# Interleaved convolution taps of 38 columns in two transfers, and a pixel ring moved by groups of blocks

## The edit

The high and low taps of a channel become one line in DRAM, in which each of 64 columns has 40 values of the high half and then 40 of the low. A channel's taps are loaded in two transfers, each for the partitions of 8 of the 16 pixel columns and each of only the 38 columns (31 + 7) that hold taps; the rest of the buffers is set to zero once by GpSimd, in the first stage. The ring is moved in four groups of 31 blocks of 32 bytes (992 bytes each) in place of one run of 151 or 167 blocks; the blanks between are set to zero once. The loads of the experts' weights are spread over five channels, and their splitting starts at channel 36.

```diff
-STEP = TR + KL + 1
+TALL = TR + KL + 1
+STEP = 2 * TALL
+TAP_COLS = 8
 RUN = 3 * TC * STEP
-LINE = RUN + (TC - 1) * STEP + TR
+LINE = (4 * TC) * STEP
-RING_BLOCKS = 3 * GROUP + (CBLOCKS - 1) * BLOCK_ROW + RBLOCKS
-RING_RUN = (RING_BLOCKS + 2 * BLOCK_ROW) * B
+GROUP_BLOCKS = (CBLOCKS - 1) * BLOCK_ROW + RBLOCKS
+RING_RUN = (4 * GROUP + BLOCK_ROW) * B
@@ load_taps
-    for half in range(2):
-        eng.dma_start(taps[c % RING][:, half, :], bass.AP(lines.tensor, lines.offset + (half * C + c) * LINE,
-                                                          [[STEP, TC], [1, TR], [1, RUN]])).then_inc(t_loaded[c % RING], 16)
+    for k in range(TC // TAP_COLS):
+        first = TC - (k + 1) * TAP_COLS + 1
+        filled = slice(first * STEP, (first + KL + TAP_COLS - 1) * STEP)
+        at = lines.offset + c * LINE + (k * TAP_COLS + first) * STEP
+        eng.dma_start(taps[c % RING][k * TAP_COLS * TR:(k + 1) * TAP_COLS * TR, filled],
+                      bass.AP(lines.tensor, at, [[STEP, TAP_COLS], [1, TR], [1, filled.stop - filled.start]])).then_inc(t_loaded[c % RING], 16)
@@ norm_statistics
-            sp.wait_ge(lines_stored, 48)
+            sp.wait_ge(lines_stored, 32)
+            sp.wait_ge(taps_cleared, RING)
             load_taps(sp, lines, channel_buffers, 0)
...
-                if n == LINES_STORED:
-                    act.wait_ge(hi_made, 1)
-                    act.dma_start(lines[0], line_hi[:]).then_inc(lines_stored, 16)
                 if n == LINES_STORED + 2:
                     act.wait_ge(lo_made, 1)
-                    act.dma_start(lines[1], line_lo[:]).then_inc(lines_stored, 16)
+                    act.dma_start(lines, line[:]).then_inc(lines_stored, 16)
...
             pool.memset(tile_x[:], 0.0).then_inc(tiles_set, 1)
+            for t in taps_of_ring:
+                pool.memset(t[:], 0.0).then_inc(taps_cleared, 1)
@@ convolve
-        EXPERTS_LOADED, EXPERTS_HALVED = 20, 32
+        EXPERTS_LOADED, EXPERTS_HALVED = (17, 19, 21, 23, 25), 36
...
-            whole = taps[c % RING][:, half, :]
+            whole = taps[c % RING][:, half * TALL:]
...
-            eng.dma_start(bass.AP(ring_x[:].tensor, ring_x[:].offset + to[0] * per_to + n % RING * RING_RUN + to_block * B,
-                                  [[to[1] * per_to, count], [1, length * B]]),
+            eng.dma_start(bass.AP(ring_x[:].tensor, ring_x[:].offset + to[0] * per_to + n % RING * RING_RUN + BLOCK_ROW * B,
+                                  [[to[1] * per_to, count], [GROUP * B, 4], [1, GROUP_BLOCKS * B]]),
                           bass.AP(source[:].tensor, source[:].offset + first * per + at + from_block * B,
-                                  [[step * per, count], [1, length * B]])).then_inc(x_moved[n % RING], 16)
+                                  [[step * per, count], [GROUP * B, 4], [1, GROUP_BLOCKS * B]])).then_inc(x_moved[n % RING], 16)
...
+            sp.wait_ge(ring_cleared, 2)
...
+            pool.memset(ring_x[:, :, 0:BLOCK_ROW * B], 0.0).then_inc(ring_cleared, 1)
+            between = ring_x[:, :, (GROUP - 1) * B:]
+            pool.memset(bass.AP(between.tensor, between.offset, [list(between.ap[0]), [RING_RUN, RING], [GROUP * B, 4], [1, (BLOCK_ROW + 1) * B]]),
+                        0.0).then_inc(ring_cleared, 1)
```

More of the change, by code:

```diff
@@ L177, in norm_statistics @@
         ws = sb("p1_ws", [C // 2, 2, KS, KS])
-        line_hi = sb("p1_line_hi", [C, LINE], F16)
-        line_lo = sb("p1_line_lo", [C, LINE], F16)
+        line = sb("p1_line", [C, LINE], F16)
         small_line = sb("p1_small_line", [C // 2, EDGE_ROWS, SMALL_COLS, TR, 2, 2], F16)
@@ L195, in norm_statistics @@
         ffn, attention = (prepare(nc, ctx) for prepare in (prepare_ffn, prepare_attention))
+        taps_cleared, taps_of_ring = sem("p1_taps_cleared"), channel_buffers[1]
         block = ctx.enter_context(nc.Block())
@@ L252, in _ @@
             act.activation(pix_mean[:], total[:, 0:COLS], ACT.Copy, scale=1.0 / C).then_inc(mean_made, 1)
-            act.wait_ge(cleared, 3)
+            act.wait_ge(cleared, 2)
             act.activation(root[:], eps[:], ACT.Sqrt).then_inc(root_loaded, 1)
@@ L287, in _ @@
             dve.memset(total_sq[:], 0.0).then_inc(sums_cleared, 1)
-            for t in (line_hi, line_lo):
-                dve.memset(t[:], 0.0).then_inc(cleared, 1)
+            dve.memset(line[:], 0.0).then_inc(cleared, 1)
             dve.memset(eps[:], LNC_EPS).then_inc(cleared, 1)
@@ L293, in lines_high @@
             def lines_high(dve):
-                dve.wait_ge(cleared, 3)
+                dve.wait_ge(cleared, 2)
                 dve.wait_ge(w_loaded, 32)
-                dve.tensor_scalar(taps_of(line_hi, LARGE_AT, STEP, KL), wl[:], W_SCALE, None, ALU.mult).then_inc(hi_made, 1)
+                dve.tensor_scalar(taps_of(line, LARGE_AT, STEP, KL), wl[:], W_SCALE, None, ALU.mult).then_inc(hi_made, 1)
             def lines_low(dve):
                 dve.wait_ge(hi_made, 1)
-                dve.scalar_tensor_tensor(taps_of(line_lo, LARGE_AT, STEP, KL), wl[:], W_SCALE, taps_of(line_hi, LARGE_AT, STEP, KL),
+                dve.scalar_tensor_tensor(taps_of(line, LARGE_AT + TALL, STEP, KL), wl[:], W_SCALE, taps_of(line, LARGE_AT, STEP, KL),
                                          ALU.mult, ALU.subtract).then_inc(lo_made, 1)
@@ L389, in convolve @@
         placed, last_squares_summed = sem("p2_biases_placed"), sem("p2_last_squares_summed")
-        params_loaded, average_made, tile_mask_made, eps_set, sums_cleared = (
-            sem(f"p2_{n}") for n in ("params", "average_made", "tile_mask_made", "eps_set", "sums_cleared"))
+        params_loaded, average_made, tile_mask_made, eps_set, sums_cleared, ring_cleared = (
+            sem(f"p2_{n}") for n in ("params", "average_made", "tile_mask_made", "eps_set", "sums_cleared", "ring_cleared"))
         x1_loaded = [sem(f"p2_x1_loaded{u}") for u in range(2)]
@@ L435, in spread_to, with shifted @@
             return matrices[:, c % 2, half].rearrange("p a b (c r) -> p a (b c) r", r=TR)
-        def shifted(eng, n, to, source, first, count, step, from_block, to_block, length):
+        def shifted(eng, n, to, source, first, count, step, from_block):
             per_to = RING * RING_RUN
@@ L454, in edges_moved @@
                     shifted(eng, n, (side * SIDE + EDGE * EDGE + row, EDGE), tile_x, first + row, TC, TR,
-                            LEAD - BLOCK_ROW + down, 0, RING_BLOCKS + 2 * BLOCK_ROW)
+                            LEAD + down)
             for side, first, right in ((0, (TC - EDGE) * TR, 1), (1, 0, -1)):
                 shifted(eng, n, (2 * SIDE + side * EDGE * TR, 1), tile_x, first, EDGE * TR, 1,
-                        LEAD + BLOCK_ROW * right, BLOCK_ROW, RING_BLOCKS)
+                        LEAD + BLOCK_ROW * right)
         def corners_moved(eng, n):
@@ L465, in corners_moved @@
                 for to, first, right in ((side * SIDE, edge + (TC - EDGE) * EDGE, 1), (edge + TC * EDGE, edge, -1)):
-                    shifted(eng, n, (to, 1), ring_x, first, EDGE * EDGE, 1, BLOCK_ROW + BLOCK_ROW * right, BLOCK_ROW, RING_BLOCKS)
+                    shifted(eng, n, (to, 1), ring_x, first, EDGE * EDGE, 1, BLOCK_ROW + BLOCK_ROW * right)
         @block.sync
@@ L480, in load_rest @@
                     sp.dma_start(x1[:, n * X1_CHUNK:(n + 1) * X1_CHUNK, :], x_own[n]).then_inc(x1_loaded[n % 2], 16)
-                if c == EXPERTS_LOADED:
-                    experts.load(sp)
+                if c in EXPERTS_LOADED:
+                    experts.load(sp, EXPERTS_LOADED.index(c))
                 if c in BIASES_PLACED:
@@ L1820, in moe_weights, with load @@
         sem(f"m0_{n}") for n in ("loaded", "scaled", "halved", "step", "drawn"))
-    def load(sp):
-        for e in range(EXPERTS):
+    def load(sp, e):
+        if e < EXPERTS:
             sp.dma_start(first[0:C, e * HID:(e + 1) * HID], w1[e]).then_inc(loaded, 16)
@@ L1826, in load @@
             sp.dma_start(bias2[:, e:e + 1], b2[e].rearrange("(n o) -> n o", o=1)).then_inc(loaded, 16)
+            return
         sp.dma_start(first[C:BIASED, :], b1.rearrange("(o e) n -> o (e n)", o=1).broadcast_to([2, EXPERTS * HID])).then_inc(loaded, 16)
@@ L2265, in program @@
     dram = lambda name, shape, dt=F32: nc.dram_tensor(name, shape, dt).ap()
-    lines = dram("lines", (2, C, LINE), F16)
+    lines = dram("lines", (C, LINE), F16)
     small_lines = dram("small_lines", (C // 2, SMALL_LINE), F16)
@@ L2298, in program @@
         channel_buffers = (right("x_c", [PIX, PLACES, 2, COLS], F32),
-                           [right(f"taps{u}", [PIX, 2, RUN], F16) for u in range(RING)],
+                           [right(f"taps{u}", [PIX, RUN], F16) for u in range(RING)],
                            [right(f"small_taps{u}", [PIX, 2, PIX * PARTS_OF_PAIR], F16) for u in range(SMALL_RING)],
```

## The computation

```python
def _dw_conv_bn(x, w, gamma, beta):          # w: (96, 1, k, k), "same" padding, one filter per channel
    y = conv_general_dilated(x, w, (1, 1), padding=((p, p), (p, p)), feature_group_count=C)
    return (y - mean(y, (0, 2, 3))) * rsqrt(var(y, (0, 2, 3)) + EPS) * gamma + beta

x = x + _dw_conv_bn(_ln_c(x), w_large, ...) + _dw_conv_bn(_ln_c(x), w_small, ...)    # k = 31 and k = 5
t = t + ffn(_ln_t(t))                         # binarized weights, quantized activations
x = x + window_attention(_ln_c(x))            # 7 x 7 windows
t = t + mixture_of_experts(_ln_t(t))          # 4 experts, 2 kept
```

## Baseline

| | |
|---|---|
| measured, median of 3 runs | 1680.32 us (1675.71 to 1707.78) |
| profiled execution: its own time, its span | 1684.87 us, 1683.1 us (core 2; the cores 1659.2 to 1683.1) |
| TensorE matmul / VectorE / ScalarE / GpSimd busy | 87% / 74% / 62% / 28% of the span |
| mean granted clock of TensorE, core 2 | 0.944 |
| first stage, 0 to 110 us | DMA engines busy 95% and more, 234 to 255 GB/s |
| convolution, 110 to 870 us | see the rows below |
| the rest, 870 to 1683 us | DMA engines busy 6%, TensorE 703.5 us |
| queue of SyncE and others (q1) | 49756 packets, 106.37 MB, 26.6% of 16 engines' span |
| queue of ScalarE (q10) | 28038 packets, 95.50 MB, 25.6% of 16 engines' span |

### One profiled run, no edit

One profiled execution on the slowest core, in us unless ns is written; L12 is line 12 of the kernel. 1 busy time (PEld: TensorE's weight loads), 2 busy tenths in 40 slices (PEclk: granted clock), 3 DMA queues, 4 the chain that ended last, 5 costly groups with the idle time before them and its releaser, 6 DMA issues. The chain is left out here.

```text
span 1683.1 us, 33594 instructions; the slowest of 8 cores (1659.2 to 1683.1 us)
## 1 busy us (share of the span) xinstructions
PE 1467.5 (87%) x12114; PEld 983.1 (58%) x12114; DVE 1246.7 (74%) x2647; ACT 1046.5 (62%) x1643; POOL 463.3 (28%) x612
## 2 busy tenths in 40 slices
PE   5857989799899899899986879977989886799998
PEld 2325667576666577667664535535666664466665
DVE  6865667577676577667646988978999995488888
ACT  3534555455555465555544648956888885688886
POOL 5000221212222122212226831102555554111110
PEclk9988999899999999999997989987999997599999
DMA  9998999999999999999960000000000000011212
GB/s 249 249 218 193 206 225 224 211 214 224 208 222 202 215 229 232 213 226 229 210 134 1 1 1 1 1 1 2 3 3 3 3 2 2 16 55 55 55 55 59
DMA packets 77958, 204.01 MB, mean 121 GB/s; under 512 B 17204, under 2 KB 36344, under 8 KB 77618
## 3 DMA queue, kind: packets, MB, share of 16 engines
q1 hardware_dynamic: 49756, 106.37, 26.6%
q10 hardware_dynamic: 28038, 95.50, 25.6%
HBM read 169.38 MB, written 4.89 MB: 104 GB/s over the span
## 5 line engine op out<-in xcount | busy, mean ns | idle before, releaser
L538 PE MATMUL p_large<-tile_x,p_matrices 128*128 128x240 f16 (+5 forms) x1440 | 430.6, 299 | 13.5 <-DVE p_matrices L684 13.5
L539 PE MATMUL p_large<-tile_x,p_matrices 128*128 128x240 f16 (+5 forms) x1440 | 430.4, 299 | 0.0
L540 PE MATMUL p_large<-tile_x,p_matrices 128*128 128x240 f16 (+5 forms) x1440 | 429.4, 298 | 0.0
L511 POOL TENSOR_TENSOR x<-x,p_small_part 128x336 f32<-128x336 f32 x47 | 43.1, 917 | 582.8 <-ACT p_small_part L648 582.8
L599 ACT ACTIVATE p_matrices<-taps 128x1920 f16<-128x1920 f16 x96 | 172.4, 1796 | 28.5 <-issue 28.5
L538 PEld LDWEIGHTS p_large<-tile_x,p_matrices 128*128 128x128 f16 x1440 | 147.0, 102 | 69.0 <-ACT p_matrices L599 14.2
L692 DVE BATCH_NORM_STATS2 p_part<-p_y 128x6 f32<-128x448 f32 x96 | 60.2, 627 | 170.6 <-PE p_means L578 89.1
L539 PEld LDWEIGHTS p_large<-tile_x,p_matrices 128*128 128x128 f16 x1440 | 142.3, 99 | 55.0 <-issue 3.9
L540 PEld LDWEIGHTS p_large<-tile_x,p_matrices 128*128 128x128 f16 x1440 | 142.4, 99 | 51.7 <-issue 5.0
L1790 POOL TENSOR_TENSOR a_p_lo<-a_p_f,a_p_hi 128x384 f16<-128x384 f32 x128 | 114.3, 914 | 120.3 <-ACT a_p_f L1641 119.6
L621 ACT ACTIVATE p_y<-p_large 128x336 f32<-128x336 f32 x96 | 42.4, 442 | 148.1 <-PE p_large L540 148.1
(11 more groups left out here) (354 smaller groups left out, 4019.0 us busy)
## 6 DMA issues: line engine op xcount, KB each, us to landing
taps<-lines ACTq DMA_DIRECT2D x186, 480.0 KB, 9.0
x_c<-in_x_tile SPq DMA_DIRECT2D x48, 448.0 KB, 9.0
p_ring_x<-tile_x SPq DMA_DIRECT2D x192, 83.5 KB
m_gates<-gates SPq DMA_DIRECT2D x16, 588.0 KB, 4.9
p_x_in<-in_x_tile SPq DMA_DIRECT2D x20, 448.0 KB, 8.3
x<-in_x_own SPq DMA_DIRECT2D x12, 672.0 KB, 10.4
p_ring_x<-tile_x SPq DMA_DIRECT2D x96, 75.5 KB
p_x_in<-in_x_tile SPq DMA_DIRECT2D x20, 336.0 KB, 9.8
```

The source lines that it names most:

```text
L538: pe.matmul(out, t_hi, hi, start=first, stop=False)
L539: pe.matmul(out, t_hi, lo, start=False, stop=False)
L540: return pe.matmul(out, t_lo, hi, start=False, stop=last)
```

## Measured

Slower: a run takes 6.5% more time than it did.

The changed kernel took 1789.73 us (median of 4 runs, 1786.25 to 1834.56) beside 1681.56 us for the kernel before in the same runs. The ratio is 1.0649, with a 95% interval from 1.0603 to 1.0694: slower by 6.5%, where 1641 us was forecast. One of the four runs of each kernel (1834.56 and 1707.78 us) was a slow one, as happens now and then with any kernel on all 8 cores, and the ratio leaves both out.

What follows compares the result with a forecast made beforehand. The prediction took DMA and TensorE together to bound the convolution; with less DMA load, TensorE would become the limit and about 40 of 62.8 us of waits come back, giving 1641 us, between 1615 and 1680.

Steps and rivals of the forecast that it cites:

- What bounds the kernel: Convolution: DMA engines busy 97% and TensorE 91 to 96% in the steady stretch, so both together hold it.
- all standing before the small kernel: TensorE before the small kernel's first product: 54.1 us in 18 waits plus 8.7 us, all 62.8 us taken as late DMA.
- Two readings: Convolution: a pair of channels is 103 matmuls; all 62.8 us of standing before the small kernel is late DMA.
- The bytes: Convolution DMA: taps 1920 to 1520 KB, ring 561 to 434 KB per pair, 16% less; 15.0 us falls to about 12.6.
- 1 us for short packets: Ring moves: perhaps 1 us more per pair for 448 packets of 992 bytes in place of 112 long ones.
- The step that failed: Convolution: DMA's 12.6 us per pair, plus perhaps 1 us, is below TensorE's 14.4 us, so TensorE becomes the limit.
- The gain: Waits before the small kernel: some two thirds of 62.8 us come back, about 40 us.
- a lower clock: Convolution: the rest of the 62.8 us stays as edge and corner latency or goes to a busier TensorE's lower clock.
- The rival that was named: Ring moves: short packets arrive later beside 6 KB tap packets, waits grow 1 us per pair, about 1715 us; slower 0.08.
- GpSimd's zeroing: First stage: the new zeroing lies beside the loads, where GpSimd has time.
- the spreading of the experts' loads: Experts' weight loads: spreading them removes one burst; no size given.

## Looking back

### Why the prediction was wrong: half of the DMA engines

**The main cause.** The change made a channel's taps two transfers of 8 pixel columns each, so that the outermost dimension on the DRAM side went from 16 to 8, and with it each transfer from 16 DMA engines to 8. All taps, 192 transfers of 64 rows of 6080 bytes (74.7 MB), then went through the same 8 engines. By the times of the packets in the trace, these carried 2 x 5.59 us of taps per pair of channels and about 6.46 us of everything else, 17.6 us (an estimate that takes everything else as spread evenly over 16 engines), and the period was 17.84 us, against 15.84 before. With as many bytes, rows and data packets and only the outer dimension back at 16, the kernel took 1616.57 us in place of 1789.73 (this run read other bytes of the line, so its taps are not the right ones). With the outer dimension at 8 in the kernel before, nothing else changed but which bytes are read, it took 1865.63 us (one run) in place of 1682.62. With right taps again, the changed kernel with a channel's taps in one transfer of 128 partitions and outer dimension 16, 21% more bytes, took 1683.23 us.

The Trainium skill has this rule in "DMA: Bandwidth & Descriptors", section "Why a DMA increments its semaphore by 16 and not by 1": the engines of a transfer are the largest number up to 16 that divides the slowest dimension, other than 1, of both access patterns, and they are the lowest-numbered ones. The traces agree on the number: by the packets of 4 bytes that a transfer leaves, one for each engine, it was 8 for 64 partitions and 8 columns and for 128 and 8, and 16 for 64 and 16 and for 128 and 16 (186 transfers of taps leave 1488 packets more at 16 than at 8). That the two transfers of a channel share one set of 8 shows in the packets of their queue in flight at once, more than 8 for only 3% of the time, against 58% before; which engines they were the trace does not show.

**What bounds the kernel.** The prediction had the DMA and TensorE both near their limit in the convolution, at 97% and 91 to 96%, and all standing before the small kernel as late DMA. That was right: with the outer dimension at 16 and the load of the DMA 16% lighter than before, that wait fell from 62.8 to 11.9 us and TensorE was busy 99 to 100% of the time from 400 to 800 us. Two readings were slightly off. A pair is 104 matmuls in the profile's count and not 103, which moves the periods by 1%, and TensorE also stood 13.5 us once for tap matrices that VectorE spreads, before as after the change.

**The bytes.** The prediction had the DMA's load fall from 15.0 to 12.6 us per pair, plus 1 us for short packets. The bytes fell as said, and the 1 us did not come: 448 ring packets of 992 bytes at 81 ns are 2.3 us per pair over 16 engines, where the long ones were 2.5. With the outer dimension at 16 the load was 5.98 + 6.78 = 12.8 us.

**The step that failed** is the next one, "That is below TensorE's 14.4 us, so TensorE becomes the limit": it took the use of all 16 engines for granted and divided the load by 16. On the 8 engines that the changed kernel uses for taps the load was 17.6 us, and that is above 14.4.

**The gain.** About 40 us was forecast, from two thirds of the wait. With the outer dimension at 16 it was 1683.59 - 1616.57 = 67 us, with taps that are not the right ones. 50.9 us of it are waits, and 18.7 us are TensorE's busy time (1467.5 to 1448.8), since its clock rose to 1.00 where the prediction had some of the gain lost to a lower clock.

**The loss, in parts.** The stand before the small kernel grew by 81.5 us (62.8 to 144.3), and TensorE's busy time by 22.9 us as its clock went from 0.97 to 0.99 down to 0.91 to 0.93; the span grew by 102.9 us.

**The rival that was named.** The prediction gave slower, at 1715 us, for the case that ring packets of 992 bytes take turns with tap packets of 6080 bytes and come late. The side was right and the mechanism was not: with the ring moved in long runs again the changed kernel took 1805.38 us, no less. Where taps ran on 16 engines, in one transfer per channel, the ring in groups made the kernel 27 us faster (1683.23 against 1710.22 us). The sum that gave 1715 us does not come out either: 1 us for each of the 48 pairs would make some 1728 us and not 1715.

**The rest.** GpSimd's zeroing cost nothing that can be seen: the first 110 us hold the same 178 matmuls as before, with 31.3 us of GpSimd in place of 21.6. What the spreading of the experts' loads is worth was not tried.

### What to carry to other kernels

When a transfer is cut or reshaped, work out its load per DMA engine, not per chip: look at the outermost dimension on both sides, and count the closing 4-byte packets in the queue's record to see on how many engines it ran. Here a DMA share near two thirds, with transfers that landed later, was the mark of some engines that were full beside others with time to spare. And before an experiment's time is believed, read in its trace that the edit acted: dimensions that form one regular walk may be joined before they reach the chip.

### What the runs showed of the hardware

- A share of the DMA of 0.67 can be a DMA that holds the kernel: by the sum of packet times, 8 engines at 17.6 of 17.84 us and the other 8 at 6.46.
- Tap packets were faster when fewer were in flight. One of 6080 bytes took 348 ns on 8 engines and 420 ns on 16; one of 3840 bytes took 203 and 273 ns. Half the engines thus cost less than twice the time.
- Short packets moved between partitions cost little: 992 bytes took 81 ns (12.2 bytes per ns), 5344 bytes 367 ns (14.6 bytes per ns).
- The granted clock was lower in stretches in which TensorE stood more: over stretches of 200 us it was 1.00 where TensorE was busy 99 to 100%, 0.95 to 0.99 at 91 to 96%, 0.91 to 0.94 at 83 to 87% and 0.90 at 79 to 84%, where 1.00 is the level of 2.4 GHz. Beside 81.5 us more of waits in the changed kernel stood 22.9 us more of TensorE's busy time at the same number of matmuls.
